# Products nobody reads, put into TensorE's waits: the last attention batch, the head of the routing and the experts

## The chip, the core and the metric

One of the eight cores of a Trainium2 chip runs the whole program. Its engines are TensorE (PE, its weight loads are shown as PEld), VectorE (DVE), ScalarE (ACT), GpSimd (POOL) and SyncE (SP); they run side by side and wait for one another by semaphores. The metric is the device time of one execution in microseconds (us); lower is better.

## The reference

A block over 16 images of 256 x 32 x 32 (x: 16, 256, 32, 32, float32) does three things in a row:

```python
x = x + _L0_conv_ref(_gn(x), L0_conv_W, L0_conv_b)
t = _to_tokens(x)                                    # 16 x 1024 x 256
t = t + _L1_attn_ref(_ln_t(t), ...)                  # 16 heads of 16; 34 queries per head are kept
t = t + _L1_ffn_ref(_ln_t(t), ...)                   # 16 experts, top 8, 128 slots each, and a shared expert
x = _from_tokens(t, x)
```

The attention scores every query against sampled keys, takes the 34 queries with the largest max-minus-mean per head, and computes softmax attention for these alone; every other row gets the mean value row. The feed-forward part routes each token to 8 of 16 experts by a softmax gate; each expert takes the first 128 assignments in token order, and a shared gated expert is added.

## The kernel before

Four programs run one after the other, each ended by a barrier of all engines (`clear_signals`, L26 to L29): `front_program` (convolution), `attention_program`, `routing_program` and `shared_program`. Every engine has its own instruction list, written out by hand, and executes it strictly in order.

**Attention.** The batches run through a pipeline. In `body(k, left)` TensorE works on batch k and, between its steps, on scores and projections of the batches behind it (`some()`, `units`). `left` counts the batches that remain. In the last batch, `left == 1`, there is no later batch, `some()` does nothing, and TensorE's list is a bare chain: `turn_maxima` (L1550), `spread_list` (L1557, which waits until VectorE has found the top 34 per head), `turn_rows` (L1568, on rows that GpSimd has gathered by indirect DMA), `project_rows` (L1576), and then for each of five chunks c of rows (four of 128 rows, one of 64): `row_scores` (L1588), `context` (L1610) and `output` (L1618) of the chunk before, `turn_rows` and `project_rows` of the chunk after, and `turn_probs` (L1598). Between `row_scores` and `turn_probs` VectorE and ScalarE compute the softmax; after `output` they split the result in two (`d_hi`, `d_lo`), and the next `turn_rows` waits for that. `spread` (L1635) puts the rows back at their tokens.

**Routing.** The list of TensorE begins with a wait for constants, then `turn` (L2458: transposes of normalised tokens), `gate` (L2473: logits) and, per batch, half of the shared expert (`half_gate_up` L2513, `half_down` L2527).

**Experts.** At the end of the routing program the rows of each expert are found (`find`) and gathered (`gather`) by indirect DMAs of GpSimd, one expert each. TensorE runs `turn_rows` (L2575), `gate_up` (L2584) and `down` (L2594) per expert, ScalarE and VectorE the gate between them (`gated`, L2432) and the weighting (`weighted`, L2438, which gives y of the expert). GpSimd adds y to the tokens with `scatter` (L2623), strictly one after the other: each waits until the one before has landed. Scatters 0 to 7 stand in the routing program, between the last finds and gathers; scatters 8 to 15 are the GpSimd list of `shared_program`, behind the barrier. VectorE finds the slots of four experts at a time (`slots`), the last four between experts 3 and 4.

**Shared.** The other half of the shared expert on TensorE (L2911, L2925, L2940, L2956, L2967). Its first load of the tokens, `load_t2(0)`, waits for all 16 scatters.

Of the kernel before, what the change touches and what calls it, by code (L numbers as in the profile page):

```python
# [15 lines left out]
P = 128  # L16
B, C, HH, WW = 16, 256, 32, 32
# [8 lines left out]
def clear_signals(nc, signals):  # L26

    nc.clear_and_free_semaphores(signals)
    nc.all_engine_barrier()  # L29


def later(b):
# [543 lines left out]
def attention_program(nc, xn_tok, t_tok, t2_tok, wq, wk, wv, wo, bq, bk, bv, bo, sample_idx,  # L576
# [6 lines left out]
    with ExitStack() as ctx:  # L583
# [10 lines left out]
        ident = sb("ident", [P, P])  # L594
# [77 lines left out]
        ps_sc = ctx.enter_context(nc.psum_tensor("a_ps_sc", [P, 2, 2, SAMPLES], F32))  # L672
# [5 lines left out]
        ps_m = ps_sc[0:HEADS, 0, :, :].rearrange("p a f -> p (a f)")  # L678
# [763 lines left out]
        def _(pe):  # L1442
# [110 lines left out]
            def spread_list(k):  # L1553

                pe.wait_ge(top_ok, k + 1)
                for c in range(NC):
                    ins = pe.matmul(ps_list[:, c, :], head_of[:, head_columns(c)], top_f[:, :], start=True, stop=True)  # L1557
                ins.then_inc(list_pe, 1)

            def turn_rows(k, c):  # L1560
                n, u = CHUNKS[c][0], NC * k + c
                pe.wait_ge(xr_in[c % 2], 16 * (3 * k + c // 2 + 1 if c % 2 == 0 else 2 * k + c // 2 + 1))
                if c > 1:

                    pe.wait_ge(dlo_ok, u - 1)
                pe.sem_inc(passed["pe"], 1)
                for h in range(HALVES):
                    ins = pe.transpose(ps_w[:, 0, h * n:h * n + n], xr[0:n, c % 2, P * h:P * h + P], ident[0:n, 0:n])  # L1568
                ins.then_inc(xr_pe, 1)

            def project_rows(k, c):
                (n, halves), u = CHUNKS[c], NC * k + c
                pe.wait_ge(xrT_ok, u + 1)
                for j, m in enumerate(halves):
                    for h in range(HALVES):
                        ins = pe.matmul(ps_w[:, 0, C + j * P:C + j * P + n], w_q[:, h, P * m:P * m + P], xrT[:, h, 0:n],  # L1576
                                        start=(h == 0), stop=(h == HALVES - 1))
                ins.then_inc(qr_pe, 1)
# [13 lines left out]
            def turn_probs(k, c):  # L1592
                n, u = CHUNKS[c][0], NC * k + c
                pe.wait_ge(prob_ok, u + 1)
                pe.sem_inc(passed["pe"], 1)
                for y in range(2):
                    for i in range(4):
                        ins = pe.transpose(ps_w[:, 1 + y, i * n:i * n + n], prob[0:n, P * (4 * y + i):P * (4 * y + i) + P],  # L1598
                                           ident[0:n, 0:n])
                    ins.then_inc(pt_pe, 1)  # L1600
# [13 lines left out]
            def output(k, c):  # L1614
                (n, halves), u = CHUNKS[c], NC * k + c
                pe.wait_ge(ctxm_ok, u + 1)
                for j, m in enumerate(halves):
                    ins = pe.matmul(ps_w[0:n, 0, C:2 * C], ctxm[:, j, 0:n], w_o[:, m, :],  # L1618
                                    start=(j == 0), stop=(j == len(halves) - 1))
                ins.then_inc(d_pe, 1)  # L1620

            def spread(k, a):
# [13 lines left out]
                                            start=(c == 0 and part is d_hi), stop=(n < P))  # L1636
                ins.then_inc(acc_pe, 1)

            def body(k, left):
                some = placer(units, k + 1, PE_UNITS if left > 1 else None)  # L1640
                ready = [False]

                def early():

                    if left > 1 and some.next() and not ready[0]:
                        pe.wait_ge(m_ok, k + 1)
                        pe.wait_ge(mean_ok, 2 * k + 4)
                        ready[0] = True
                    some()

                turn_maxima(k)
                if left > 1:
                    mean_value(k + 1)
                    mean(k + 1)
                early()
                if left > 1:
                    keys(k + 1)
                early()
                if left > 1:
                    common_row(k + 1)  # L1660
                early()
                if left > 1:
                    values(k + 1)
                early()
                if left > 2:
                    turn_tokens(k + 2)
                early()
                early()
                if left > 1 and not ready[0]:
                    pe.wait_ge(m_ok, k + 1)  # L1670
                    pe.wait_ge(mean_ok, 2 * k + 4)
                if left > 1 and some.done() > 1:

                    pe.wait_ge(s_gain, UNITS * (k + 1) + some.done())
                spread_list(k)

                pe.wait_ge(own_ok, k + 1)
                some()
                if left > 2:
                    turn_samples(k + 2)  # L1680
                some()

                if left > 1:
                    for s in range(4):
                        pe.wait_ge(f_free[s], F_PER[s] * (k + 2) + (EARLY_PER[s] if left > 2 else 0))
                else:
                    pe.wait_ge(m_ok, k + 1)
                pe.wait_ge(kv_in, 48 * k + 48)
                turn_rows(k, 0)
                project_rows(k, 0)  # L1690
                for c in range(NC):
                    row_scores(k, c)
                    some()
                    if c > 0:
                        context(k, c - 1)
                    some()
                    if c > 0:
                        output(k, c - 1)
                    some()
                    if c < NC - 1:  # L1700
                        turn_rows(k, c + 1)
                    some()
                    if c < NC - 1:
                        project_rows(k, c + 1)
                    some()
                    turn_probs(k, c)
                    some()
                context(k, NC - 1)
                output(k, NC - 1)
                for a in range(4):  # L1710
                    some()
                    spread(k, a)
                some()
                if left > 2:

                    pe.wait_ge(t2_ok, 4 * k + 4)
                    sampled_keys(k + 2)
                some()
                some()
                if left > 2:  # L1720
                    queries(k + 2)
# [29 lines left out]
PER_GROUP = EXPERTS // BATCHES_OF  # L1751
# [14 lines left out]
def routing_program(nc, t2_rows, xn2_rows, route_tab, sg_tab, gate_w, shared_gate_w, expert_gu, expert_down,  # L1766
                    c_ident, c_later, c_slot, c_expert, shared_gu, shared_down, sw, er):

    with ExitStack() as ctx:
# [10 lines left out]
        ident = sb("ident", [P, P])  # L1780
        later_f = sb("later_f", [P, P])
        later_t = sb("later_t", [P, P], BF16)
        ones = sb("ones", [P, P], BF16)
# [68 lines left out]
        ps_g = ctx.enter_context(nc.psum_tensor("r_ps_g", [P, 4, 512], F32))  # L1852
# [594 lines left out]

        @block.tensor
        def _(pe):
            pe.wait_ge(const_in, 16 * N_CONST)  # L2450

            def turn(b, s, j):
# [116 lines left out]
            def turn_rows(e):  # L2569
                if e % PER_GROUP == 0:  # L2570
                    pe.wait_ge(xg_in[e // PER_GROUP], 16 * PER_GROUP)
                if e > 1:
                    pe.wait_ge(xgT_ok, e - 1)
                for h in range(HALVES):
                    ins = pe.transpose(ps_t[:, e % 2, P * h:P * h + P], xg[:, e, P * h:P * h + P], ident[:, :])  # L2575
                ins.then_inc(xg_pe, 1)

            def gate_up(e):
                pe.wait_ge(xgT_ok, e + 1)
                if e > 1:  # L2580
                    pe.wait_ge(act_ok, e - 1)
                for u in range(2):
                    for h in range(HALVES):
                        ins = pe.matmul(ps_g[:, e % 2, P * u:P * u + P], w_gu[:, e, h, INNER * u:INNER * u + INNER],  # L2584
                                        xgT[:, e % 2, h, :], start=(h == 0), stop=(h == HALVES - 1))
                ins.then_inc(gu_pe, 1)

            def down(e):
                if e == 0:
                    pe.wait_ge(expert_in, 32)  # L2590
                pe.wait_ge(act_ok, e + 1)
                if e > 1:
                    pe.wait_ge(y_ok, e - 1)
                pe.matmul(ps_g[:, 2 + e % 2, 0:C], actT[:, e % 2, :], w_down[:, e, :], start=True, stop=True  # L2594
                          ).then_inc(down_pe, 1)

            turn_rows(0)
            turn_rows(1)
            gate_up(0)
            for e in range(EXPERTS):  # L2600
                if e + 2 < EXPERTS:
                    turn_rows(e + 2)
                if e + 1 < EXPERTS:
                    gate_up(e + 1)
                down(e)


SCATTERS_FIRST = 8
# [462 lines left out]
```

## Time and profile before

| | us |
|---|---|
| median of 3 runs (lowest, highest) | 3493.83 (3485.55, 3504.91) |
| the profiled execution, its own time | 3485.16 |
| span of the profile | 3483.4 |
| busy in the span: PE, DVE, ACT, POOL | 2986.5, 2139.9, 1669.7, 675.2 |
| mean granted clock of TensorE, as a share of full speed | 0.915 |

The profile is of one execution; times inside it count from the start of its span. The granted clock is that of TensorE alone and has two levels, 2.4 GHz (1.00) and 1.2 GHz (0.50); a value between them is a mean over a stretch. The duration of a matmul is from its start to the modelled end of its result; matmuls that follow each other overlap, so that what one costs in a row of equals is the distance of their starts.

### The profile page before, as it was taken

To read this page: it belongs to the slowest core of one execution; us is meant where nothing else is said; L and a number is where in the kernel's file an instruction comes from. 1 tells how busy PE (TensorE), PEld (TensorE's weight loads), DVE (VectorE), ACT (ScalarE), POOL (GpSimd) and SP (SyncE) were. 2 spreads that over 40 slices of the span, in tenths; PEclk is the share of its full clock that TensorE was granted. 3 is DMA by queue.
4 is the path that set the end of the run, shared out by engine and by line. 5 is a ranking of instruction groups with operands and counts; after the bars stand their busy time and mean duration, and the time that the engine had idled before them with its cause. 6 is when DMAs were issued, how large, how long until landed. Compare 5 with 4: busy or idle time off the path is not lost. (4 is left out here: it accounts for less than half of the span.)

```text
span 3483.4 us, 67580 instructions
## 1 busy us (share of the span) xinstructions
PE 2986.5 (86%) x21008; PEld 2388.0 (69%) x21008; DVE 2139.9 (61%) x7608; ACT 1669.7 (48%) x3061; POOL 675.2 (19%) x632
## 2 busy tenths in 40 slices
PE   7995888889888898898888988889856999968999
PEld 3443677767667676676766767677645788857888
DVE  4653776576776766767757576676753676643443
ACT  2653654544545546455454454544523566523333
POOL 4882020220201202112022020220220100041000
PEclk9997998889999989999998888999977999989999
DMA  5984443232332323424323242332313644334433
GB/s 164 283 260 141 111 103 92 83 93 80 96 100 85 95 77 85 112 75 107 89 84 91 70 109 71 85 104 62 86 56 101 194 131 138 104 100 127 147 121 109
DMA packets 277043, 385.20 MB, mean 111 GB/s; under 512 B 42704, under 2 KB 213856, under 8 KB 272736
## 3 DMA queue, kind: packets, MB, share of 16 engines
q1 hardware_dynamic: 266336, 358.76, 35.8%
q0 software_dynamic: 10496, 24.13, 2.9%
q8 instruction: 71, 1.16, 0.1%
q14 instruction: 140, 1.15, 0.1%
HBM read 149.75 MB, written 96.67 MB: 71 GB/s over the span
## 5 line engine op out<-in xcount | busy, mean ns | idle before, releaser
L1253 DVE CUSTOM_DVE_ANT_0 a_gain<-a_ps_sc,a_gain 128x256 f32<-128x256 f32 x2048 | 769.4, 421 | 335.6 <-ACT a_gain L1043 211.3
L1543 PE MATMUL a_ps_sc<-a_k_st,a_q_st 128*128 128x256 f32 x4096 | 809.9, 331 | 142.7 <-DVE a_mx L1253 113.8
L1043 ACT ACTIVATE a_gain<-a_ps_sc 128x512 f32<-128x512 f32 x1024 | 593.7, 598 | 511.0 <-PE a_ps_sc L1543 407.9
L1543 PEld LDWEIGHTS a_ps_sc<-a_k_st,a_q_st 128*128 128x128 f32 x4096 | 618.5, 209 | 291.0 <-DVE a_mx L1253 185.4
L913 POOL DMA_INDIRECT a_xr<-xn_tok,a_pick_row x80 | 77.6, 970 | 1692.3 <-DVE a_pick_row L1296 1598.0
L426 PE MATMUL f_ps_conv<-f_pad,f_w_all 32*32 32x512 f32 x4608 | 211.3, 626 | 10.6 <-DMA f_bias_t<-conv_b 9.2
L1610 PEld LDWEIGHTS a_ps_w<-a_probT,a_v_tok 128*128 128x128 f32 x1536 | 206.9, 217 | 16.2 <-issue 15.5
L1610 PE MATMUL a_ps_w<-a_probT,a_v_tok 128*128 128x128 f32 (+1 forms) x1536 | 213.3, 302 | 0.5 <-ACT a_probT L1074 0.5
L1588 PE MATMUL a_ps_w<-a_kT,a_q_bd 128*128 128x512 f32 (+1 forms) x384 | 201.8, 659 | 10.3 <-DVE a_q_bd L1306 7.1
L931 POOL TENSOR_SCALAR a_hot<-a_iota,a_pick_f 128x256 fp32r<-128x256 f32 (+1 forms) x160 | 180.4, 1142 | 1.4
L1253 DVE DVE_READ_ACCUMULATOR2_ANT a_mx<- 128x1 f32 x2048 | 169.7, 83 | 0.0
L1058 ACT ACTIVATE a_prob<-a_ps_w,a_mneg 128x1024 f32<-128x1024 f32 (+1 forms) x80 | 89.1, 1114 | 145.0 <-DVE a_mneg L1319 145.0
L1314 DVE TENSOR_REDUCE a_rmax<-a_ps_w 128x1 f32<-128x1024 f32 (+1 forms) x80 | 97.7, 1222 | 97.8 <-PE a_ps_w L1588 97.7
L1635 PE MATMUL a_ps_w<-a_d_hi,a_hot 128*128 128x256 f32 x640 | 150.9, 290 | 1.0 <-issue 1.0
L426 PEld LDWEIGHTS f_ps_conv<-f_pad,f_w_all 32*32 32x32 f32 x4608 | 84.0, 105 | 82.0 <-issue 72.7
L1635 PE MATMUL a_ps_w<-a_d_lo,a_hot 128*128 128x256 f32 x512 | 132.0, 289 | 0.0
L2852 DVE TENSOR_TENSOR s_act_f<-s_silu,s_ps_gu 128x512 f32<-128x512 f32 x64 | 44.1, 688 | 140.7 <-ACT s_silu L2789 140.7
L1635 PEld LDWEIGHTS a_ps_w<-a_d_hi,a_hot 128*128 128x128 f32 x640 | 121.1, 199 | 2.9 <-issue 2.9
L1588 PEld LDWEIGHTS a_ps_w<-a_kT,a_q_bd 128*128 128x128 f32 (+1 forms) x384 | 64.0, 183 | 81.9 <-issue 69.0
L2513 PE MATMUL r_ps_g<-r_x_hi,s_w_hi 128*128 128x512 f32 x256 | 106.9, 418 | 8.7 <-ACT r_w_down L2133 8.4
L2925 PE MATMUL s_ps_gu<-s_xT_hi,s_w_hi 128*128 128x512 f32 x256 | 104.6, 409 | 1.4 <-DVE s_xT_lo L2843 1.4
L1449 PE MATMUL a_ps_w<-a_wv_hi,a_xT_hi 128*128 128x256 f32 x256 | 80.0, 312 | 28.0 <-DVE a_row_next L1236 28.0
(277 smaller groups left out, 6595.1 us busy)
## 6 DMA issues: line engine op xcount, KB each, us to landing
a_q_st<-a_q_hi SPq DMA_DIRECT2D x256, 128.0 KB
a_q_st<-a_q_lo SPq DMA_DIRECT2D x256, 128.0 KB
f_xin<-x SPq DMA_DIRECT2D x32, 512.0 KB, 8.3
f_xres<-x SPq DMA_DIRECT2D x64, 256.0 KB, 4.5
t_tok<-f_t_sb SPq DMA_DIRECT2D x16, 1024.0 KB, 7.8
xn_tok<-f_xn_sb SPq DMA_DIRECT2D x16, 1024.0 KB, 4.5
a_xn<-xn_tok SPq DMA_DIRECT2D x16, 1024.0 KB, 6.0
a_k_st<-a_ks_hi SPq DMA_DIRECT2D x512, 32.0 KB
```

Source lines behind the costliest of these rows:

```text
L426: ins = pe.matmul(ps_conv[32 * j:32 * j + 32, q, :], w_all[32 * q:32 * q + 32, h, tap, :], pad[32 * q:32 * q + 32, s, h, y:y + HH, WIDE * ...
L931: pool.tensor_scalar(hot[0:n, a % 2, c, :], iota[0:n, :], pick_f[0:n, c:c + 1], -2.0 * P * a, ALU.subtract, ALU.is_equal).then_inc(hot_ok, 1)
L1043: act.activation(gain[:, u % 2].rearrange("p a s -> p (a s)"), ps_sc[:, u % 2, 1, :], ACT.Relu).then_inc(s_gain, 1)
L1058: act.activation(prob[0:n, :], ps_w[0:n, 2:4, :].rearrange("p a f -> p (a f)"), ACT.Exp, bias=mneg[0:n, c:c + 1], scale=SCALE, accum_out=p ...
L1253: ins = dve.tensor_tensor_reduce(gain[:, u % 2, j, :], ps_sc[:, u % 2, 0, HALF * j:HALF * j + HALF], gain[:, u % 2, j, :], 1.0, NEG, ALU.a ...
L1314: dve.tensor_reduce(rmax[0:n, c:c + 1], ps_w[0:n, 2:4, :].rearrange("p a f -> p (a f)"), AX.X, ALU.max).then_inc(rmax_ok, 1)
L1543: ins = pe.matmul(ps_sc[:, u % 2, part, HALF * j:HALF * j + HALF], q_st[:, s, P * i:P * i + P], k_st[:, s, j, HALF * part:HALF * part + HA ...
L1588: ins = pe.matmul(ps_w[0:n, 2 + y, :], q_bd[:, j, 0:n], kT[:, m, tok(y)], start=(j == 0), stop=(j == len(halves) - 1))
L1610: ins = pe.matmul(ps_w[:, 0, j * P:j * P + n], v_tok[:, i, P * m:P * m + P], probT[:, i, 0:n], start=(i == 0), stop=(i == TILES - 1))
L1635: ins = pe.matmul(ps_w[:, a, C * i:C * i + C], hot[:, a % 2, c, P * i:P * i + P], part[:, c, :], start=(c == 0 and part is d_hi), stop=(n ...
L2513: ins = pe.matmul(ps_g[:, HALF_RING[m], :], w[:, h, cols], x[:, h, :], start=(i == 0), stop=(i == len(passes) - 1))
L2925: ins = pe.matmul(ps_gu[:, g % 2, u, :], w[:, h, cols], x[:, h, at], start=(i == 0), stop=(i == len(passes) - 1))
```

## The change

A function issues `count` matmuls of a square matrix with itself, repeated four times along the columns, so 128 x 512 outputs into one PSUM bank. Nothing reads them, and none of them signals anything. It is called at three places.

- Last batch of the attention (`idle(left, n)` acts only where `left == 1`), with the float32 identity: 40 ahead of `spread_list`, 11 behind the wait for `own_ok`; in the loop over chunks 2 after each `output`, 8 after the first later `turn_rows` and 1 after each other, 1 in the last chunk in place of that step, 1 after each `turn_probs`; 1 after the last `output`.
- Head of the routing, with a bfloat16 matrix of ones: 48, ahead of the wait for the constants.
- Experts, with the float32 identity: 32 ahead of the first `turn_rows`, 17 ahead of `down(5)`, 12 after the last `down`. Two waits stand ahead of the 32 (for the running counts of the last batch, which were read from the bank that is written).

```diff
+def idle_products(pe, bank, square, count):
+
+    for _ in range(count):
+        pe.matmul(bank, square[:, :], square[:, None, :].broadcast_to([P, 4, P]), start=True, stop=True)
...
+            spare = ps_sc[:, 1, 0, :].rearrange("p (a t) -> p a t", a=4)
+
+            def idle(left, count):
+
+                if left == 1:
+                    idle_products(pe, spare, ident, count)
...
+                idle(left, 40)
                 spread_list(k)
 
                 pe.wait_ge(own_ok, k + 1)
+                idle(left, 11)
...
                     if c > 0:
                         output(k, c - 1)
+                        idle(left, 2)
                     some()
                     if c < NC - 1:
                         turn_rows(k, c + 1)
+                        idle(left, 1 if c > 0 else 8)
                     some()
                     if c < NC - 1:
                         project_rows(k, c + 1)
+                    else:
+                        idle(left, 1)
                     some()
                     turn_probs(k, c)
+                    idle(left, 1)
                     some()
                 context(k, NC - 1)
                 output(k, NC - 1)
+                idle(left, 1)
...
         def _(pe):
+            pe.wait_ge(later_ok, 1)
+            idle_products(pe, ps_g[:, 0, :].rearrange("p (a t) -> p a t", a=4), ones, 48)
             pe.wait_ge(const_in, 16 * N_CONST)
...
+            pe.wait_ge(kept_ok, 3 * B - 2)
+            pe.wait_ge(incl_ok, B)
+            spare = ps_m[:, :].rearrange("p (a t) -> p a t", a=4)
+            idle_products(pe, spare, ident, 32)
             turn_rows(0)
...
+                if e == PER_GROUP + 1:
+                    idle_products(pe, spare, ident, 17)
                 down(e)
+            idle_products(pe, spare, ident, 12)
```

## Rows read from the trace of the kernel before

**Rows 1.** Stretches: us, PE busy (instructions), granted clock, DMA share, GB/s.

```profile
2579.00:2608.00 29.00, 17.78 (x54) 0.58 0.06 19
...
2620.50:2644.00 23.50, 17.66 (x84) 0.85 0.00 0
2644.00:2658.50 14.50, 12.85 (x56) 0.53 0.00 1
...
3100.00:3106.00 6.00, 5.30 (x22) 0.56 0.53 167
```

**Rows 2.** PE in order of time, last batch: start, us, ..., [idle before <-releaser].

```profile
2579.30 2.34 PE L1557 MATMUL a_ps_sc<-a_top_f,a_head_of 16*128 16x34 f32 x10 [21.16 <-DVE a_top_f L1282]
2586.60 0.66 PE L1568 MATMUL a_ps_w<-a_ident,a_xr 128*128 128x128 f32 x2 [4.96 <-DMA a_xr<-xn_tok,a_pick_row]
...
2589.40 3.78 PE L1588 MATMUL a_ps_w<-a_kT,a_q_bd 128*128 128x512 f32 x4 [0.44 <-DVE a_q_bd L1306]
...
2597.57 1.23 PE L1576 MATMUL a_ps_w<-a_xrT,a_w_q 128*128 128x128 f32 x4 [4.06 <-ACT a_xrT L1050]
...
2609.91 0.41 PE L1568 MATMUL a_ps_w<-a_ident,a_xr 128*128 128x128 f32 x2 [0.98 <-issue]
2610.79 0.71 PE L1576 MATMUL a_ps_w<-a_xrT,a_w_q 128*128 128x128 f32 x4 [0.47 <-ACT a_xrT L1050]
...
2613.20 1.96 PE L1588 MATMUL a_ps_w<-a_kT,a_q_bd 128*128 128x512 f32 x4 [0.83 <-ACT a_probT L1074]
...
2642.93 0.68 PE L1598 MATMUL a_ps_w<-a_ident,a_prob 64*128 64x64 f32 x8 [1.60 <-ACT a_prob L1065]
```

**Rows 3.** PE groups by form, whole span: records, busy us, mean ns, idle before.

```profile
L2594 PE MATMUL r_ps_g<-r_w_down,r_actT 128*128 128x256 f32 x32 | 10.8, 423 | 10.8 <-DVE r_actT L2432 10.8
```

**Rows 4.** DVE in order of time, behind the list of picked rows.

```profile
2581.68 0.34 DVE L1287 TENSOR_TENSOR a_ctxm<-a_ps_sc,a_rank_of 128x170 f32<-128x170 f32 x1 [2.43 <-PE a_ps_sc L1557]
```

**Rows 5.** Head of the routing in order of time, DVE and then PE.

```profile
2669.23 0.17 DVE L2215 MEMSET r_ones<- 128x128 bf16 x1 [3.59 <-PEq L29]
...
2683.67 0.23 DVE L2392 CAST r_later_t<-r_later_f 128x128 bf16<-128x128 f32 x1 [5.58 <-DMA r_expert<-const_expert]
...
2684.35 3.75 PE L2458 MATMUL r_ps_t<-r_ident,r_xn 128*128 128x128 f32 x16 [19.44 <-ACT r_xn L2110]
...
2712.33 0.63 PE L2513 MATMUL r_ps_g<-r_x_lo,s_w_hi 128*128 128x512 f32 x1
2712.76 0.63 PE L2513 MATMUL r_ps_g<-r_x_hi,s_w_lo 128*128 128x512 f32 x1
```

**Rows 6.** PE in order of time, experts.

```profile
3086.60 0.28 PE L2527 MATMUL r_ps_g<-s_down_hi,r_act_lo 128*128 128x256 f32 x1
3100.04 1.09 PE L2575 MATMUL r_ps_t<-r_ident,r_xn 128*128 128x128 f32 x4 [13.17 <-DMA r_w_down<-L_ffn_expert_down_w]
...
3106.77 0.67 PE L2594 MATMUL r_ps_g<-r_w_down,r_actT 128*128 128x256 f32 x2 [1.38 <-DVE r_actT L2432]
...
3123.87 1.22 PE L2594 MATMUL r_ps_g<-r_w_down,r_actT 128*128 128x256 f32 x2 [9.13 <-DVE r_actT L2432]
...
3146.08 0.70 PE L2594 MATMUL r_ps_g<-r_w_down,r_actT 128*128 128x256 f32 x2 [0.26 <-DVE r_actT L2432]
```

**Rows 7.** POOL in order of time: scatters 0 and 5, and 8 behind the barrier.

```profile
3108.91 1.65 POOL L2623 DMA_INDIRECT t_rows<-e_y,e_write_u  x1 [3.64 <-DVE e_y L2438]
...
3132.11 1.63 POOL L2623 DMA_INDIRECT t_rows<-e_y,e_write_u  x1 [0.50 <-issue]
...
3150.04 1.55 POOL L2623 DMA_INDIRECT t_rows<-e_y,e_write_u  x1 [5.79 <-POOLq L29]
```

**Rows 8.** DVE in order of time: y of the last expert.

```profile
3146.89 0.48 DVE L2438 TENSOR_SCALAR e_y<-r_ps_g,r_w_slot 128x256 f32<-128x256 f32 x1 [0.47 <-PE r_ps_g L2594]
```

**Rows 9.** Line 29 (the barrier) between 3140 and 3152.

```profile
L29 PEldq DRAIN  x1: 13/13/13, 3148.5 to 3148.5; - x1
```

**Rows 10.** PE in order of time, shared program.

```profile
3194.25 1.26 PE L2911 MATMUL s_ps_o<-s_ident,s_xn 128*128 128x128 f32 x8 [1.28 <-DVE s_xT_lo L2843]
```

## The prediction

> **What bounds the kernel now.** I read four views. First the stretches with their granted clock: the last attention batch runs much of its work at half clock, 17.78 us of matmuls at a mean clock of 0.58, 17.66 at 0.85 and 12.85 at 0.53, and the first experts 5.30 at 0.56 [rows 1]. Second, TensorE in order of time in that batch: it does a step, waits for the result to go through ScalarE, VectorE or a gather, and does the next [rows 2]. The chain is serial, so both a slow step and a step that starts late move the end one for one. Third, the experts in order of time on TensorE, GpSimd and VectorE [rows 6 to 8]: there the scatters set the end. Scatter 0 waits for y of expert 0, each later one for the one before, 8 to 15 stand behind the barrier, and the shared program's first rows wait for all of them. Fourth, the shared program: TensorE waits there just 1.28 us for what these rows release [rows 10], and is busy from then to the end. So what delays the scatters, or the barrier, comes through to the end.
>
> The products can thus gain what half clock costs, and lose wherever they outlast the wait that they fill.
>
> **The price of one product.** A float32 matmul is two records on TensorE: the 16 `down` calls are 32 [rows 3], the two matmuls of one `row_scores` are four [rows 2]. Those four are 128x512, the shape of the new products, and take 1.96 us at full clock and 3.78 at half [rows 2]. Matmuls of 512 columns in a row of equals stand 0.43 us apart while each lasts 0.63 [rows 5]: the last outlasts its slot by 0.20. So one float32 record costs (1.96 - 0.20) / 4 = 0.44, which is two cycles of 2.4 GHz per column, 0.427; **a product costs 0.853 us at full clock**, twice that at half. The lower bound is one record, 0.427, the upper one 1.71. I take 0.853, from the row of the same shape.
>
> The Trainium skill ("TensorE: Matmul & The Clock Gate", Back-to-back issue gap) gives 518 warm cycles for 512 columns. By that a product would be an estimated 0.22 us, all of them would end inside their waits, and my sum would be about -14 us instead of a loss; the rows of this shape show four times as much, and the measurement decides.
>
> **Last batch, what is lost.** A product can start 0.2 us before the modelled end ahead of it, so a wait holds its own length plus 0.2.
>
> - 40 products take 34.1 us. They start at 2558.1 and the list of the top rows ends the wait 21.16 us later [rows 2]: 34.1 - 21.4 = 12.8 us late. Queued behind them are `spread_list` and all else of the batch; nothing else is running that could hide it.
> - 11 take 9.4 us. They start when VectorE has written the picked rows, 2581.68 + 0.34 [rows 4]; the gather lands at 2586.60 [rows 2]. 9.4 - 4.6 = 4.8.
> - 8 take 6.8 against 4.06 + 0.2 [rows 2]: 2.6.
> - In each of the chunks 1 to 3: two products, 1.71, against 0.98 + 0.2, and one, 0.85, against 0.47 + 0.2, cost 0.5 + 0.2; the one behind `turn_probs` fits into 0.83 + 0.2 [rows 2]. Three times 0.7 is 2.1.
> - Chunk 4: three products, 2.56, against 1.60 + 0.2 [rows 2]: 0.8.
>
> Together 23.1 us.
>
> **Last batch, what is won.** With TensorE filled, I expect full clock throughout, as in the row of 1.96 us. Work b at mean clock c then shrinks by b(1 - c): 17.78 x 0.42 + 17.66 x 0.15 + 12.85 x 0.47 = 7.5 + 2.6 + 6.0 = 16.1 us [rows 1]. One `row_scores` alone gives 3.78 - 1.96 = 1.8 of it. All of it is on the chain. Net: **+7.0 us**.
>
> **Head of the routing.** These are bfloat16, one record, nearest the one-pass row: 0.43 us at half clock, half of that at full. From the memset of the ones at 2669.4 all 48 at half clock would end at 2689.9, 5.5 us behind the transposes' present start of 2684.35; with a third of them at half clock they end at 2683 [rows 5], in time. The gain is at most half of the 3.75 us of transposes, and VectorE stands waiting for the constants until 2683.67 [rows 5] whatever TensorE does. I take 0, from -1.9 to +5.5.
>
> **Experts.** The two added waits are for counts long written; nothing is held by them.
>
> - 32 products take 27.3 us from 3086.7; the present wait is 13.17 [rows 6]: 13.9 us late. Half clock in the first 6 us costs 5.30 x 0.44 = 2.3 now [rows 1], and `down(0)` waits 1.38 for VectorE, which is at the slots of another four experts [rows 6] and will have done them. So y of expert 0, and scatter 0 [rows 7] with it, come 13.9 - 2.3 - 1.4 = **10.2 us** later. Every later scatter follows; so do the finds and gathers between them on GpSimd, and experts 5, 8 and 12, which wait for those.
> - 17 products: the steps from 3100.04 to the wait ahead of `down(5)` take 14.7 us now [rows 6], 11.0 then; 3114.0 + 11.0 + 14.5 is 3139.3 instead of 3123.87. Its y follows by 1.3 (as the last: 3146.08 to 3147.37 [rows 6, 8]), at 3140.6, while scatter 5 has moved from 3132.11 [rows 7] to 3142.3. Hidden by the scatters, with 1.7 us to spare; without that cover it would cost its 5.2.
> - 12 products take 10.2 us after the last `down`, from 3146.6 + 10.2 to 3167.0. A barrier follows, at which TensorE drains [rows 9]. Scatter 8 now starts 2.67 us after the last y [rows 7, 8]; then 2.67 after TensorE is done, 3167.2 + 2.67 = 3169.9 instead of 3150.04: **+19.8 us**, which contains the 10.2.
>
> Shared program: TensorE is quiet again between the barrier and its first loads, so I count no gain; its slack of 1.28 us in [rows 10] is a wait for the scatters and absorbs nothing.
>
> **Sum.** 7.0 + 0 + 19.8 = +26.8 us on the profiled execution's 3485.2: 3512. That execution is as fast as the fastest of the three runs; their median is 3493.8, and on it the sum gives **3521**, +0.77%. The three runs lie within 0.3% of their median; about 0.5% is what a measurement of this kernel can tell from no change.
>
> **Rivals.**
>
> *A product is half as long* (one record's time, 0.427), chance 0.09. Speaking for it: 11 x 0.427 is 4.7 for a wait of 4.6, 8 are 3.4 for 4.3, 2 are 0.85 for 1.18, 32 are 13.7 for 13.4. Against it: the 32 records and the four in 1.96 us [rows 2, 3]. Then the batch keeps its 16.1 but for 0.1, scatter 0 stays, and the tail's 5.1 us move the barrier by 4.5: -11.5, 3482, not slower. Between the two prices the loss begins at about 0.62 us a product.
>
> *The tail is hidden*: the barrier does not wait for TensorE's products, chance 0.13. Then the experts cost 10.2 and the sum is +17.2: 3511. Against it stands the drain in [rows 9]; it shows no length of a drain with work ahead of it. The Trainium skill (same page, the table at its head) has TensorE's queue 64 deep, so the 24 records and their loads could stand in the queue while its list goes on; no run here shows it.
>
> *The products do not raise the clock*, chance 0.04. At 1.71 each the batch loses 46.9 + 14.2 + 9.4 + 11.8 + 3.3 and wins nothing, the experts lose 59.7: +145, 3639. Against it: the row of 1.96 us, at full clock with less work around it.
>
> **Chances.** My case 0.70, the rivals 0.09, 0.13, 0.04, and 0.04 for mixtures. The range, 3500 to 3536, takes in the hidden tail and the head's 5.5, each with the runs' scatter of about 10; it leaves out the first and third rival. Slower by over 0.5%: nearly all of my case, half of the hidden tail, the third rival, 0.75; within 0.5%: 0.21; faster 0.04.
>
> **What would show it.** In the changed kernel's profile: 276 new float32 records 0.43 us apart; `spread_list` following the 40 at once, about 13 us later relative to `turn_maxima`; clock 1.00 over the whole last batch; the first expert transpose 27 us after the last `half_down`, with no wait; scatter 0 about 10 us and scatter 8 about 20 us later relative to that `half_down`. It is wrong if the new records stand 0.43 us apart but one to a product, if waits remain behind the products, or if the barrier opens while they run.

## The result and the profile after

The changed kernel is slower: 3531.34 us median of 14 runs (3507.52 to 3548.94) against 3500.53 of 14 runs of the kernel before (3485.55 to 3527.76), ratio 1.0107 [1.0081, 1.0134] (the time after over the time before, with a 95% interval). The forecast was 3521 us, 1.0078. The ratios here and in the table below leave out runs that count as disturbed, 10 of the 29 of the kernel before that ran beside e1 to e4 but only 4 of the 42 of those four, and most of them stand higher than the means say. Over all runs the means are 3532.2 and 3504.1, 28.1 us apart, with an interval of 11 (1.96 times the joint standard error) to either side. The profiled execution took 3531.98.

The page's first lines have 324 more records on TensorE than the 21008 before, which are 276 float32 records (two to a product) and the 48 of the routing; the other engines' work is unchanged.

```profile
span 3530.2 us, 68228 instructions
...
PE 3107.7 (88%) x21332; PEld 2444.7 (69%) x21332; DVE 2140.9 (61%) x7608; ACT 1672.7 (47%) x3061; POOL 676.8 (19%) x632
```

TensorE in order of time in the last batch (start, us, instruction, idle before it and who ended it). Lines have moved: the products are L35, `spread_list` L1563, `row_scores` L1594. These rows answer to [rows 2].

```profile
2578.63 1.04 PE L1556 MATMUL a_ps_sc<-a_ident,a_mx 128*16 128x128 f32 x8 [1.32 <-DVE a_mx L1259]
2579.51 34.50 PE L35 MATMUL a_ps_sc<-a_ident 128*128 128x512 f32 x80
2613.94 1.30 PE L1563 MATMUL a_ps_sc<-a_top_f,a_head_of 16*128 16x34 f32 x10
2615.67 9.71 PE L35 MATMUL a_ps_sc<-a_ident 128*128 128x512 f32 x22 [0.43 <-DVE a_ctxm L1293]
2625.21 0.38 PE L1574 MATMUL a_ps_w<-a_ident,a_xr 128*128 128x128 f32 x2
...
2627.22 1.98 PE L1594 MATMUL a_ps_w<-a_kT,a_q_bd 128*128 128x512 f32 x4 [0.44 <-DVE a_q_bd L1312]
...
2629.26 7.03 PE L35 MATMUL a_ps_sc<-a_ident 128*128 128x512 f32 x16
...
2643.16 1.88 PE L35 MATMUL a_ps_sc<-a_ident 128*128 128x512 f32 x4
2644.88 0.38 PE L1574 MATMUL a_ps_w<-a_ident,a_xr 128*128 128x128 f32 x2
...
2675.14 2.74 PE L35 MATMUL a_ps_sc<-a_ident 128*128 128x512 f32 x6
```

The 40 products are 80 records in 34.4 us, 0.861 us a product. The wait of 21.16 us ahead of `spread_list` is gone, and the list starts 35.31 us behind `turn_maxima` instead of 22.21 (2557.09 to 2579.30): 13.1 us later. The 11 and the 8 outlast their waits in the same way. What was won is seen in the steps: `spread_list` 1.30 instead of 2.34, the first `row_scores` 1.98 instead of 3.78. The clock over the batch, against 0.53 to 0.85 in [rows 1]:

```profile
2580.00:2612.00 32.00, 32.00 (x76) 14.20 (x75) 18.70 (x25) 0.00 (x0) 0.00 (x0) 1.00 0.00 1
2612.00:2640.00 28.00, 26.66 (x83) 13.12 (x82) 3.29 (x9) 4.09 (x7) 19.39 (x18) 1.00 0.07 19
2640.00:2670.00 30.00, 28.67 (x137) 17.86 (x136) 8.13 (x19) 12.18 (x21) 0.96 (x1) 1.00 0.01 4
```

Head of the routing, beside [rows 5]: the products take 12.71 us and end 2.4 us before the transposes can start, which wait for ScalarE.

```profile
2699.11 12.71 PE L35 MATMUL r_ps_g<-r_ones 128*128 128x512 bf16 x48 [4.54 <-DVE r_ones L2236]
2714.22 1.06 PE L2481 MATMUL r_ps_t<-r_ident,r_xn 128*128 128x128 f32 x8 [2.40 <-ACT r_xn L2131]
```

Experts on TensorE, then GpSimd's scatters 0, 5 and 8, then the drain of the barrier, beside [rows 6, 7, 9].

```profile
3111.05 0.28 PE L2550 MATMUL r_ps_g<-s_down_hi,r_act_lo 128*128 128x256 f32 x1
3111.16 27.63 PE L35 MATMUL r_ps_m<-r_ident 128*128 128x512 f32 x64
3138.63 0.60 PE L2598 MATMUL r_ps_t<-r_ident,r_xn 128*128 128x128 f32 x4
...
3149.32 14.76 PE L35 MATMUL r_ps_m<-r_ident 128*128 128x512 f32 x34
3163.91 0.59 PE L2617 MATMUL r_ps_g<-r_w_down,r_actT 128*128 128x256 f32 x2
...
3175.72 1.91 PE L2607 MATMUL r_ps_g<-r_xgT,r_w_gu 128*128 128x128 f32 x8
...
3182.97 0.70 PE L2617 MATMUL r_ps_g<-r_w_down,r_actT 128*128 128x256 f32 x2 [0.25 <-DVE r_actT L2453]
3183.51 10.46 PE L35 MATMUL r_ps_m<-r_ident 128*128 128x512 f32 x24
```

```profile
3143.66 1.65 POOL L2653 DMA_INDIRECT t_rows<-e_y,e_write_u  x1 [13.89 <-DVE e_y L2459]
...
3166.96 1.63 POOL L2653 DMA_INDIRECT t_rows<-e_y,e_write_u  x1 [0.52 <-DVE e_y L2459]
...
3195.88 1.55 POOL L2653 DMA_INDIRECT t_rows<-e_y,e_write_u  x1 [18.10 <-POOLq L29]
```

```profile
L29 PEldq DRAIN  x1: 13/13/13, 3194.3 to 3194.3; - x1
```

Two readings of these rows matter below. Scatter 5 names y as what ended its wait, but y of expert 5 was written at 3165.10 (VectorE's row, the first below), 1.9 us before it, and the gap of 0.52 is the 0.50 of [rows 7]: the 17 products stayed hidden. And `gate_up` of one of the last experts takes 1.91 us, where the kernel before took 1.06 (the second row):

```profile
3164.62 0.48 DVE L2459 TENSOR_SCALAR e_y<-r_ps_g,r_w_slot 128x256 f32<-128x256 f32 x1 [5.41 <-PE r_ps_g L2617]
```

```profile
3139.91 1.06 PE L2584 MATMUL r_ps_g<-r_xgT,r_w_gu 128*128 128x128 f32 x8
```

Scatter 0 stands 32.6 us behind the last `half_down` instead of 22.3. The 12 products end at 3193.97, the drain comes at 3194.3 and scatter 8 at 3195.88: the barrier waits for them.

**Where the time went.** I cut each profiled execution at four marks on its own path: the start of `turn_maxima` of the last batch, the last record of `spread`, the last `half_down` ahead of the experts, and scatter 8. Before and after (all in us):

| stretch | before | after | change | forecast |
|---|---|---|---|---|
| start of the span to last `turn_maxima` | 2557.1 | 2578.6 | +21.5 | 0 |
| last batch, to the last `spread` | 107.5 | 115.7 | +8.1 | +7.0 |
| routing, to the last `half_down` | 422.0 | 416.8 | -5.2 | 0 |
| experts, to scatter 8 | 63.4 | 84.8 | +21.4 | +19.8 |
| scatter 8 to the end | 333.4 | 334.3 | +1.0 | 0 |

From `turn_maxima` on it is 25.3 us (926.3 to 951.6), about the forecast 26.8. The other 21.5 lie ahead of the first changed instruction. TensorE has the same 16120 matmuls there in both kernels; they kept it busy for 2185.66 us before, at a mean granted clock of 0.92, and for 2206.07 after, at 0.91: 20.4 us more, while VectorE's busy time is the same (1673.49 and 1673.56, the third pair of numbers in these rows). So nearly all of the 21.5 us is the lower clock. What had to be explained first is whether that came by chance or by the added code.

```profile
0.00:2557.00 2557.00, 2185.66 (x16120) 1694.47 (x16120) 1673.49 (x6143) 1275.87 (x2353) 564.05 (x514) 0.92 0.39 107
0.00:2578.00 2578.00, 2206.07 (x16120) 1716.05 (x16120) 1673.56 (x6140) 1279.01 (x2353) 564.87 (x514) 0.91 0.39 106
```

### The profile page after: what moved, and what is told of

Its sections match the earlier page's. It is cut to its first block and busy times, and to the rows that moved or that the text cites. A ratio compares the mean times of both kernels' runs of the same rounds, so it can differ in the third digit from the quotient of the medians.

```text
span 3530.2 us, 68228 instructions
## 1 busy us (share of the span) xinstructions
PE 3107.7 (88%) x21332; PEld 2444.7 (69%) x21332; DVE 2140.9 (61%) x7608; ACT 1672.7 (47%) x3061; POOL 676.8 (19%) x632
## 5 line engine op out<-in xcount | busy, mean ns | idle before, releaser
L1549 PEld LDWEIGHTS a_ps_sc<-a_k_st,a_q_st 128*128 128x128 f32 x4096 | 627.4, 212 | 288.2 <-DVE a_mx L1259 183.9
L1594 PE MATMUL a_ps_w<-a_kT,a_q_bd 128*128 128x512 f32 (+1 forms) x384 | 192.2, 632 | 7.1 <-DVE a_q_bd L1312 6.6
L1594 PEld LDWEIGHTS a_ps_w<-a_kT,a_q_bd 128*128 128x128 f32 (+1 forms) x384 | 61.8, 177 | 77.7 <-issue 65.6
```

What stands on the lines that cost most here:

```text
L1549: ins = pe.matmul(ps_sc[:, u % 2, part, HALF * j:HALF * j + HALF], q_st[:, s, P * i:P * i + P], k_st[:, s, j, HALF * part:HALF * part + HA ...
L1594: ins = pe.matmul(ps_w[0:n, 2 + y, :], q_bd[:, j, 0:n], kT[:, m, tok(y)], start=(j == 0), stop=(j == len(halves) - 1))
```

## The experiments

All were timed beside the kernel before (e2 with 6 runs, each other with 12); the last columns of the table at the end of this section give the times. The stretches are of one profiled execution each. My theory for them all: a product costs 0.86 us, the batch wins what half clock costs and pays what outlasts a wait, the experts only pay, and what lies ahead of the batch is chance.

**The parts alone.** e1 keeps the products of the last batch, e2 those among the experts, e3 those at the head of the routing.

```diff
 e1
-            idle_products(pe, ps_g[:, 0, :]..., ones, 48)
-            idle_products(pe, spare, ident, 32)
-                    idle_products(pe, spare, ident, 17)
-            idle_products(pe, spare, ident, 12)
 e2: the 48 and the calls of idle(left, n) left out; e3: all but the 48 left out
```

> Only the products of the last attention batch; none in the routing's head, none among the experts. My theory (each product costs 0.853 us and the batch pays for what outlasts its waits): the stretch from turn_maxima of the last batch to its last spread record grows by 7 to 8 us, all behind it keeps its length, and the ratio is about 1.002. Rival (the extra 10 us of the result come from the added code slowing the batches ahead of the last one): the same 7 to 8 us in the last batch and about 10 more ahead of it in most executions, a ratio of about 1.005.

> Only the 32, 17 and 12 products among the experts. My theory: scatter 0 stands about 10 us later and scatter 8 about 20 us later relative to the last half_down record, the end follows by 20, ratio about 1.006, with the 17 hidden. Rival (the unchanged attention loop pays in any program that is longer): 20 plus some 10 us, ratio about 1.009.

> Only the 48 products at the head of the routing. My theory: turn(0) starts no later, gate and the first half_gate_up run partly at full clock, 2 to 4 us are won, ratio 0.999, not told apart from 1. Rival (added code as such costs about 10 us somewhere): ratio about 1.003.

Measured from `turn_maxima` to the end: +6, +26 and -3 us. The sum is 29, the whole change's 25. In e1 the batch costs 10 us, above the 7 to 8 expected: it took 117.6 us, 2 more than in the whole change, as its `turn_maxima` and the first of its 40 products ran at half clock. In e2 scatter 8 came 21.6 us later, as expected. e3 was expected to win 2 to 4 us. It has its -3 in the routing, but so has e1 (416.9), which has no products there. Over all kernels of the table the routing takes 416.8 to 422.0; the six with the 48 have a mean of 419.3, the eight without one of 419.3. No gain of the 48 is to be seen, and differences of up to 5 us between two single stretches say nothing. The last `turn_maxima` came at 2602.6, 2592.4 and 2584.3, also in e2 and e3, whose attention does what that of before does. But the ratios, 1.0040, 1.0129 and 1.0047, all came out nearer to those of the rivals, by which the added code itself costs some 10 us (1.005, 1.009 and 1.003), than to mine (1.002, 1.006 and 0.999). So the kernel before had to be profiled again.

**The kernel before, once more**, with no edit.

> The kernel before, unchanged, profiled once more. Theory A (where the last batch begins is a matter of the clock in the batches ahead of it and differs from run to run): turn_maxima of the last batch starts some 15 to 45 us later than the 2557 of the first profile, as in the four runs so far (2584 to 2603), and the stretch from there to the end is 926 us within 4. Theory B (the added code makes the batches ahead slower): it starts within 5 us of 2557. Ratio 1.000 in both.

The last batch begins at 2591.74, 34.7 us later than in the first profile of the same kernel, and the stretch from there to the end is 925.1 instead of 926.3. TensorE's 16120 matmuls ahead of it took 2222.46 us, 36.8 more than in the first profile, at a mean clock of 0.90 instead of 0.92. And the ratio of these runs to others of the same kernel is 1.0031 with no code added, about the size that the rivals of e1 and e3 stood on. This is theory A. It shows the other way round as well: the last batch began at 2562 to 2569 in four kernels with added code (e8, e10, e11, e12). The first profile of before, at 2557, has the earliest start of all fourteen. TensorE around the last `turn_maxima` of e5, and ahead of it:

```profile
2591.74 1.88 PE L1550 MATMUL a_ps_sc<-a_ident,a_mx 128*16 128x128 f32 x8 [1.34 <-DVE a_mx L1253]
2614.78 1.49 PE L1557 MATMUL a_ps_sc<-a_top_f,a_head_of 16*128 16x34 f32 x6 [21.16 <-DVE a_top_f L1282]
```

```profile
0.00:2591.00 2591.00, 2222.46 (x16120) 1733.46 (x16120) 1673.53 (x6140) 1278.49 (x2353) 564.11 (x514) 0.90 0.38 106
```

**Half the price.** e4: all counts and places, products of 256 columns.

```diff
-        pe.matmul(bank, square[:, :], square[:, None, :].broadcast_to([P, 4, P]), start=True, stop=True)
+        pe.matmul(bank[:, 0:2, :], square[:, :], square[:, None, :].broadcast_to([P, 2, P]), start=True, stop=True)
```

> All products at their places and in their counts, each with 256 columns instead of 512, so 0.427 us by the rows of this case. My theory: the 40 take 17.1 us and end inside the wait for the list, spread_list no longer moves, all waits but the tail hold their products, the clock stays up; the last batch is then about 16 us shorter than before, scatter 0 keeps its place or comes 2 us earlier, and the 12 at the end (5.1 us) push scatter 8 by some 4 us: 11 to 15 us less than before, ratio about 0.996. Rival (products so short leave the clock at half speed in most of the batch): the won 16 us shrink to less than 5 and the ratio is 1.000 or above.

From `turn_maxima` to the end it is 8 us shorter than before: the first rival's condition, put there by hand, gives its sign in the trace. The time does not tell it from no change (-7.0 ± 13, ratio 1.0025). The batch gives 13.4 us of the 16 expected: the 40 now end inside their wait and `spread_list` runs at full clock, but the 11 behind it took 6.58 us for a wait of 4.6, as the clock fell again (a mean of 0.64 from 2628 to 2632). From there to the end of the batch it was 1.00.

```profile
2604.60 18.62 PE L35 MATMUL a_ps_sc<-a_ident 128*128 128x256 f32 x80
2625.97 1.30 PE L1563 MATMUL a_ps_sc<-a_top_f,a_head_of 16*128 16x34 f32 x10 [2.75 <-DVE a_top_f L1288]
2627.70 6.58 PE L35 MATMUL a_ps_sc<-a_ident 128*128 128x256 f32 x22 [0.43 <-DVE a_ctxm L1293]
```

```profile
2628.00:2632.00 4.00, 4.00 (x13) 3.25 (x13) 0.40 (x3) 0.00 (x0) 2.56 (x3) 0.64 0.12 35
2634.20:2697.00 62.80, 56.17 (x330) 41.90 (x329) 18.33 (x45) 19.74 (x35) 15.57 (x15) 1.00 0.05 15
```

The experts cost 6.7, more than the 4 expected, and scatter 0 came no earlier (22.5).

**No tail.** e6 leaves out the 12 after the last `down`.

```diff
-            idle_products(pe, spare, ident, 12)
```

> The whole change but the 12 products after the last down. My theory: the barrier opens with the last y, scatter 8 follows it by 2.7 us and comes some 10 us earlier than with them, so from turn_maxima of the last batch to the end 941 us instead of 951.6, ratio about 1.004. Rival (the 12 are hidden, since the list of scatters sets the end): no change, 951, ratio 1.008.

Scatter 8 stands 73.5 us behind the last `half_down` instead of 84.8: 11.3 earlier. The rival is out. Of the 10.6 us expected for the whole stretch 7.1 came (944.5), as the routing took 3.1 more and the rest 1.1. Scatter 8 follows the last `down` (3209.00) by 3.2 us, and by 12.9 with the 12.

```profile
3212.23 1.55 POOL L2652 DMA_INDIRECT t_rows<-e_y,e_write_u  x1 [6.88 <-POOLq L29]
```

**Only what fits.** e7 has whole products, fewer; e8 half-width ones, cut where they outlast.

```diff
 e7
-                idle(left, 40)
+                idle(left, 24)
-                idle(left, 11)
+                idle(left, 5)
-                        idle(left, 2)
+                        idle(left, 1)
-                        idle(left, 1 if c > 0 else 8)
+                        idle(left, 0 if c > 0 else 5)
-            idle_products(pe, spare, ident, 32)
+            idle_products(pe, spare, ident, 15)
 e7 and e8: the 17 and the 12 left out; e8 with e4's edit, 48 for 40, 30 for 32
```

> Whole products, but only so many as end inside the wait they fill: 24 for 40, 5 for 11, 5 for 8, 1 for 2 after an output, none after the later turn_rows, 15 for 32, none for 17 and 12. My theory: the batch no longer pays and keeps its clock, from turn_maxima to the last spread record 94 us instead of 107.5; the routing's head 2 to 5 us shorter; scatter 0 and scatter 8 1 to 2 us earlier; from turn_maxima to the end about 909, 17 less than before, ratio about 0.995. Rival (with the waits only partly filled the clock falls again in the chunks): the batch wins less than 7 us, ratio 0.998 or above.

> Products of 256 columns: 48 ahead of spread_list, then 11, 8, 2, 1, 1 as in the change, 48 at the head of the routing, 30 ahead of the first expert, none ahead of down(5) and none after the last down. My theory: 94 us from turn_maxima to the last spread record as with half the width before, and scatter 8 no later than in the kernel before, so from turn_maxima to the end about 909, ratio about 0.995. Rival (the 17 and 12 also gave something back by keeping the clock up in the last experts and in the shared program): 915 or more, ratio 0.998 or above.

The batches take 92.1 and 93.4 us, as expected or better. But to the end it is 913.6 and 915.3, not 909. Some 3 us of the difference stand in the rest, which takes 332.8 to 337.5 over all kernels; so e8's 915.3, which lies in its rival's range, does not show that the 17 and the 12 gave anything back there. And scatter 0 came no earlier (23.7 and 22.8 us behind the last `half_down`, before 22.3 and 22.6). The trace of e7 says why, on TensorE and then on VectorE:

```profile
3104.22 13.04 PE L35 MATMUL r_ps_m<-r_ident 128*128 128x512 f32 x30
3117.62 0.65 PE L2598 MATMUL r_ps_t<-r_ident,r_xn 128*128 128x128 f32 x4 [0.36 <-DMA r_xn<-xn_rows,r_read_u]
...
3125.17 1.19 PE L2617 MATMUL r_ps_g<-r_w_down,r_actT 128*128 128x256 f32 x2 [4.37 <-DVE r_actT L2453]
```

```profile
3121.51 0.49 DVE L2430 TENSOR_SCALAR r_le<-r_t,r_slot 128x512 f32<-128x512 f32 x1 [7.17 <-DMA r_t<-route_tab,r_row_u]
...
3124.14 0.69 DVE L2445 TENSOR_REDUCE r_w_slot<-r_le 128x4 f32<-128x512 f32 x1
3124.75 0.47 DVE L2453 TENSOR_TENSOR r_actT<-r_gate_s,r_ps_g 128x128 f32<-128x128 f32 x2
```

`turn_rows` and `gate_up` run at full clock, and `down(0)` then waits 4.37 us instead of 1.38 for VectorE, which has the slots of another four experts ahead of it in its list and finds them when a gather has brought their rows. `down(0)` starts 20.2 us behind the last `half_down` before, 21.1 here. Full clock in these first experts was worth nothing in e7 and e8.

**The batch alone, and its two halves.** e9 (run again as e12) has e7's counts in the batch and nothing else; e10 of these only the 24 ahead of `spread_list`, e11 only the rest.

```diff
 e10
-                if left == 1:
+                if left == 1 and count == 24:
 e11
+                if left == 1 and count != 24:
```

> The trimmed products of the last batch alone (24, 5, 5, 1 after an output, 1 after turn_probs, 1 in the last chunk, 1 at the end); none in the routing and among the experts. My theory after the runs so far (only the batch has something to win; among the experts VectorE's slots set scatter 0, so full clock there is worth nothing): 92 to 94 us from turn_maxima to the last spread record, scatter 0 and scatter 8 at 22.6 and 63.2 us behind the last half_down, from turn_maxima to the end 908 to 912, ratio about 0.9955. Rival (the head's 48 or the experts' 15 were worth something in the trimmed kernel): 914 or more.

> The trimmed products of the last batch alone once more, against new runs of the kernel before. My theory: from turn_maxima of the last batch to the end 908 to 913 us again, wherever turn_maxima falls, and 13 to 17 us less than before in the time, ratio 0.995 to 0.9965. Rival (the stretch's gain is given back in the time): the ratio's interval is centred on 1.000.

> Only the 24 ahead of spread_list. Theory A (the clock falls again in the waits of the chain, so what comes ahead of the chain helps only its first steps): spread_list 1.3 us instead of 2.3, full clock for the first chunk at most, 102 to 106 us from turn_maxima to the last spread record instead of 107.5 to 109.8. Theory B (once up, the clock stays up through the short waits of the chunks): 94 us as with all products.

> Only the products behind spread_list (5, 5, 1 and so on), none ahead of it. Theory A (the products in the chain hold the clock by themselves, after a start at half speed in which the first 5 take up to 8.5 us for a wait of 4.6): spread_list stays at 2.3 us, the first steps are 3 to 5 us worse than with the 24, 97 to 100 us from turn_maxima to the last spread record. Theory B (without the 24 the clock never comes up in the chain): 107 or more.

e9 and e12: 909.7 and 909.4 from `turn_maxima` to the end, some 16 us less than the 925.7 of the two profiles of before, ratios 0.9967 [0.9929, 1.0004] and 0.9955 [0.9920, 0.9991]. By the stretch this is the fastest version, and the products of the batch are all of its gain; by their times e8, e9, e11 and e12 are not told apart. Of the 24 alone nothing came: 107.3 us, where theory A had 102 to 106. The rows show its mechanism, but not its gain. Behind the 24 the gather leaves 5.12 us of idle time, and the steps are at half clock again.

```profile
2586.05 1.30 PE L1563 MATMUL a_ps_sc<-a_top_f,a_head_of 16*128 16x34 f32 x10
2592.47 0.66 PE L1574 MATMUL a_ps_w<-a_ident,a_xr 128*128 128x128 f32 x2 [5.12 <-DMA a_xr<-xn_tok,a_pick_row]
...
2595.27 3.15 PE L1594 MATMUL a_ps_w<-a_kT,a_q_bd 128*128 128x512 f32 x4 [0.44 <-DVE a_q_bd L1312]
```

Those in the chain alone gave 11.7 (95.8 us), a little better than expected; the first five take 6.82 us, as they start at half clock, and from then on it is full.

```profile
2592.30 2.35 PE L1563 MATMUL a_ps_sc<-a_top_f,a_head_of 16*128 16x34 f32 x10 [21.16 <-DVE a_top_f L1288]
2595.08 6.82 PE L35 MATMUL a_ps_sc<-a_ident 128*128 128x512 f32 x10 [0.43 <-DVE a_ctxm L1293]
...
2603.75 1.98 PE L1594 MATMUL a_ps_w<-a_kT,a_q_bd 128*128 128x512 f32 x4 [0.45 <-DVE a_q_bd L1312]
```

All kernels, one row each: the stretches as above and their sum, from `turn_maxima` to the end; then the difference of the means of all runs from those of the kernel before beside them, with its 95% interval, and the ratio:

| | batch | routing | experts | rest | sum | means, us | ratio |
|---|---|---|---|---|---|---|---|
| before | 107.5 | 422.0 | 63.4 | 333.4 | 926.3 | | |
| e5 before again | 108.5 | 419.6 | 62.9 | 334.1 | 925.1 | +12.5 ± 12 | 1.0031 [0.9995, 1.0068] |
| after | 115.7 | 416.8 | 84.8 | 334.3 | 951.6 | +28.1 ± 11 | 1.0107 [1.0081, 1.0134] |
| e1 batch only | 117.6 | 416.9 | 63.5 | 334.1 | 932.1 | +10.2 ± 13 | 1.0040 [0.9988, 1.0092] |
| e2 experts only | 109.8 | 421.7 | 85.0 | 335.7 | 952.3 | +24.9 ± 18 | 1.0129 [1.0051, 1.0207] |
| e3 head only | 107.3 | 417.3 | 63.4 | 335.7 | 923.6 | +1.9 ± 11 | 1.0047 [1.0002, 1.0092] |
| e4 half width | 94.2 | 420.0 | 70.2 | 333.4 | 917.7 | -7.0 ± 13 | 1.0025 [0.9973, 1.0076] |
| e6 no tail | 115.7 | 419.9 | 73.5 | 335.4 | 944.5 | +18.1 ± 13 | 1.0058 [1.0015, 1.0101] |
| e7 trimmed | 92.1 | 420.3 | 64.9 | 336.4 | 913.6 | -7.5 ± 11 | 0.9969 [0.9927, 1.0012] |
| e8 half width, cut | 93.4 | 421.5 | 63.8 | 336.6 | 915.3 | -19.8 ± 11 | 0.9948 [0.9909, 0.9987] |
| e9 batch trimmed | 93.3 | 419.5 | 64.1 | 332.8 | 909.7 | -17.5 ± 10 | 0.9967 [0.9929, 1.0004] |
| e12 the same | 92.0 | 419.8 | 63.1 | 334.5 | 909.4 | -14.7 ± 12 | 0.9955 [0.9920, 0.9991] |
| e10 list only | 107.3 | 417.5 | 66.2 | 335.5 | 926.5 | +9.4 ± 12 | 1.0041 [1.0002, 1.0081] |
| e11 chain only | 95.8 | 417.2 | 63.2 | 337.5 | 913.7 | -13.2 ± 12 | 0.9951 [0.9913, 0.9990] |

Measured from the 925.7 of the two profiles of before, every sum but one lies within the interval of its means. The exception is e5, where two sets of runs of one and the same kernel differ by a little more than their interval. The stretch, cut inside one execution, is the sharper measure, as the clock ahead of the batch stays out of it.

## Why the prediction was off, step by step

- **Price of a product**: 0.853 forecast, 0.861 measured. The Trainium skill has 518 warm cycles for 512 columns ("TensorE: Matmul & The Clock Gate", Back-to-back issue gap). The Trainium skill's page "FP8 and Floating Point Precision" (TensorE Precision Notes) counts four passes for true float32; four times 518 cycles at 2.4 GHz are an estimated 0.863 us, and the trace agrees with 0.861. Taken for the whole product, as I weighed them, the 518 were a quarter of it.
- **Last batch**: +7.0 forecast, +8.1 measured (7.2 against e5's batch). The 40 cost 13.1 for 12.8; the clock was 1.00 throughout, as foreseen. In e12, with counts that fit and the clock at 1.00 as well, the batch is 15.5 us shorter than before; that is what was won, for the 16.1 forecast, and the other 23.6 of the changed kernel are what was lost, for 23.1.
- **Head of the routing**: 0, as taken. The -5.2 of the single pair of profiles lies within the 5.2 by which that stretch differs among all kernels.
- **Experts**: scatter 0 came 10.3 later for 10.2 forecast, and the 17 stayed hidden, with 1.9 us to spare for 1.7. But scatter 8 came 21.4 later for 19.8, and here a term was mis-sized. The last `down` was put 10.2 behind, as if it just followed scatter 0; it was 12.4 behind. TensorE's wait for the gathered rows of expert 12 ended 10.8 later, and the steps behind it took 1.6 more, as TensorE was at half clock again for some 3 us (`gate_up` 1.91 at 3175.72, before 1.06), of which the prediction has nothing. The tail cost 9.0 for 9.6, as scatter 8 came 1.9 behind the products' end and not 2.67. Two forecast credits, 2.3 for the clock and 1.4 for VectorE, came out (the first transpose is 14.1 later, scatter 0 only 10.3), but only because the 32 run so late that the slots are done; e7 and e8 show no gain to be had there.
- **The sum, and its base**: this step failed. The sum of 26.8 stands against 25.3 in the trace and 28.1 ± 11 between the means; that it comes so near is in part luck, as the batch and the experts together cost 2.7 more than forecast and the routing's stretch was 5.2 shorter. But I put it on 3493.8, the median of three runs, and gave it "the runs' scatter of about 10". The 14 runs of before have a mean of 3504.1 and a range of 42 us; with the sum that is 3531, against a measured mean of 3532.2. The measured median of 3531 lies inside my range of 3500 to 3536, but by the ratio, 37 us on the median of 3500.5, the changed kernel stands at 3538, outside it. The first profile and the three runs were on the fast side of what this kernel does: over the runs of this study it took 3455.2 to 3554.7 us, and two sets of its runs differ by 12.5 (e5). The mean time less the stretch, which is what lies ahead of the last batch, is 3532.2 - 951.6 = 2580.6 after and 3504.1 - 925.7 = 2578.4 before (925.7 is the mean of its two profiles): the added code makes it no slower that these runs can show. The interval of the means takes in the ratio's 37 as well as the trace's 25; what the change costs within it, beyond the 25 to 26 of the trace, stays open.
- **Rivals**: half the price was the right condition for the other sign (e4); the hidden tail is out by the drain at 3194.3 and by e6; that the clock would not rise is out by the 1.00.

## What to carry to other kernels

Filler work, products that nobody reads, must be cut to the wait that it fills, by the price of its own records: a float32 product cost two of them, and with counts that fit, the same idea turned from 26 us of loss to 16 of gain, by the stretches. Here it paid only where TensorE's own steps set the end; look for the next releaser (the slots of VectorE among the experts) and keep it away from a barrier. Where runs of one kernel scatter by nearly 3%, cut the trace at marks on the path and compare stretches, and put a forecast on more than three runs.

## What the runs showed of the hardware

The scatter of the runs goes with the clock: in the 29 runs of the kernel before beside e1 to e4 the time falls by 24 us for each 0.01 of mean granted clock, and around that line a standard deviation of only 3.4 us is left. The clock also came up and fell with no filler near: in e10 `row_scores` took 3.15, 3.75, 1.95 and 3.66 us in the first four chunks. And the same 40 products took 34.50 us behind a `turn_maxima` of 1.04 us, and 35.70 in e1, behind one of 1.88, at half clock.
